# First layer-norm roots on GpSimd, bias rounding off VectorE, and half tiles at two stage changes

## The edit

The first roots (three Newton steps in place of four) are computed by GpSimd as soon as the variances are there, ahead of its low parts; the roots of x of the later batches, on GpSimd already, also take three steps. The turns without a reader ahead of the first context tile go from 10 to 22, and the bias loads are issued later. Row statistics go straight into their last place. The roots ahead of the first product take three steps. The first four tiles of the first product are made in two halves of 256 columns, the first half behind two of the four turned tiles of x. The rounding of both biases goes from VectorE to GpSimd. The first hidden tile is quantised and cast in two halves. The w1 statistics go from slots 10 and 12 to 12 and 14, and two of the last additions of b2 are made one sequence earlier.

```diff
@@ -112,7 +112,7 @@
-    w1_stats_at = {at: n - n % 4 + 2 * (n % 4) for at, n in w1_table(10, 12).items()}
+    w1_stats_at = {at: n - n % 4 + 2 * (n % 4) for at, n in w1_table(12, 14).items()}
     w1_round_at = w1_table(13, 15, UN + 1, UN + 3)
@@ -601,16 +607,21 @@
-            def newton(b, part):
+            def newton(b, part, ready=None):
...
                 if part == 0:
-                    pool.wait_ge(x_vars, b)
-                for n in range(2):
+                    pool.wait_ge(x_vars, b + 1)
+                for n in range(2 - part):
                     own.link(pool, pool.tensor_tensor(t, y, y, ALU.mult))
...
                     own.link(pool, pool.tensor_tensor(t, t, three_halves[:, :], ALU.add))
-                    own.link(pool, pool.tensor_tensor(y, y, t, ALU.mult))
+                    last = pool.tensor_tensor(y, y, t, ALU.mult)
+                    if ready is None or part == 0:
+                        own.link(pool, last)
+                    else:
+                        last.then_inc(ready, 1)
@@ -659,6 +670,8 @@
+            newton(0, 0)
+            newton(0, 1, roots_ready)
             for n in "qv":
@@ -671,8 +684,32 @@
             pool.partition_all_reduce(g_xall, g_xmax, P, bass.bass_isa.ReduceOp.max).then_inc(xmax_all, 1)
+            def round_bias(dst, b_, s_, n):
+                ra, rb, rc = rnd_a[:, 0:n], rnd_b[:, 0:n], rnd_c[:, 0:n]
+                big, magic = float(1 << 22), 1.5 * float(1 << 23)
+                own.link(pool, pool.tensor_tensor(ra, ra, b_, ALU.mult))
+                own.link(pool, pool.tensor_scalar(rb, ra, big, -big, ALU.min, ALU.max))
+                own.link(pool, pool.tensor_tensor(ra, ra, rb, ALU.subtract))
+                own.link(pool, pool.tensor_scalar(rc, rb, magic, None, ALU.add))
+                own.link(pool, pool.tensor_scalar(rc, rc, magic, None, ALU.subtract))
+                own.link(pool, pool.tensor_tensor(ra, ra, rc, ALU.add))
+                return pool.tensor_tensor(dst, ra, s_, ALU.mult)
+            pool.wait_ge(bias_scales, 1)
+            pool.wait_ge(small2_in, 32)
+            round_bias(b1q[:, :], b1_c[:, :], s1[:, :], FT).then_inc(b1_rounded, 1)
+            pool.tensor_copy(wide[:, :, :], s_w2[:, :].unsqueeze(2).to_broadcast([P, KT, P])).then_inc(wide_ready, 1)
             pool.wait_ge(hmax_ready, 1)
             pool.partition_all_reduce(g_hall, g_hmax, P, bass.bass_isa.ReduceOp.max).then_inc(hmax_all, 1)
+            pool.wait_ge(bias_scales, 2)
+            own.link(pool, round_bias(b2_c[:, :], b2_c[:, :], scale2_c[:, :], KT))
+            pool.wait_ge(row_turned, 1)
+            pool.tensor_copy(wide[:, :, :], b2_c[:, :].unsqueeze(2).to_broadcast([P, KT, P])).then_inc(wide_ready, 1)
@@ -827,8 +864,8 @@
-                if number >= TT:
-                    pe.wait_ge(x_placed, number - 1)
+                if number >= TT + 2:
+                    pe.wait_ge(x_placed, number - 3)
                 turn_tile(xqb, number % TT, x_bank(number), number, x_bf16, x_turned)
@@ -853,7 +890,7 @@
                 if use == ("C", 0):
-                    idle_turns(10, banks[:, 5, 0:P])
+                    idle_turns(22, banks[:, 5, 0:P])
                 if n >= 8:
@@ -908,24 +945,43 @@
                 turn_w2(n)
-                idle_products(4 if n < W2_AHEAD - 1 else 14, banks[:, 0, :])
+                idle_products(4 if n < W2_AHEAD - 1 else 8, banks[:, 0, :])
             pe.wait_ge(work_done, ALL_OTHERS)
...
             pe.wait_ge(w1_placed, FT)
-            for t in range(TT):
-                turn_x(t)
-                if t % 2 == 1:
-                    idle_products(3, banks[:, 0, :], w1T)
+            def half_product(f, i):
+                for k in range(KT):
+                    mm = pe.matmul(banks[:, f, cut(i, S // 2)], w1T[:, k, cut(f)], xqT[:, k, cut(i, S // 2)],
+                                   start=(k == 0), stop=(k == KT - 1))
+                return mm
+            turn_x(0)
+            turn_x(1)
+            idle_products(2, banks[:, 3, :], w1T)
+            pe.wait_ge(x_placed, 1)
+            pe.wait_ge(x_odd_placed, 1)
+            half_product(0, 0)
+            turn_x(2)
+            half_product(1, 0)
+            turn_x(3)
+            half_product(2, 0)
+            half_product(3, 0)
+            pe.wait_ge(x_placed, 2)
+            pe.wait_ge(x_odd_placed, 2)
             def first_product(n):
-                pe.wait_ge(x_placed, n * TT + TT)
+                if n > 0:
+                    pe.wait_ge(x_placed, n * TT + TT - 2)
                 for f in range(FT):
...
                         pe.wait_ge(acc1_taken, n * FT + (f - 3))
-                    for k in range(KT):
-                        mm = pe.matmul(banks[:, f % 4, :], w1T[:, k, cut(f)], xqT[:, k, cut(n % 2, S)],
-                                       start=(k == 0), stop=(k == KT - 1))
+                        for k in range(KT):
+                            mm = pe.matmul(banks[:, f % 4, :], w1T[:, k, cut(f)], xqT[:, k, cut(n % 2, S)],
+                                           start=(k == 0), stop=(k == KT - 1))
+                    else:
+                        mm = half_product(f, 1)
                     mm.then_inc(acc1_ready, 1)
@@ -944,7 +1000,7 @@
             turn_row(0)
-            idle_products(14, banks[:, 6, :], w2T)
+            idle_products(12, banks[:, 6, :], w2T)
             pe.wait_ge(acc1_taken, B * FT)
@@ -954,12 +1010,17 @@
                 for f in range(FT if k < B - 1 else FT - LAST_TILES):
-                    pe.wait_ge(hq_ready, k * FT + (f + 1))
+                    if k == 0 and f == 0:
+                        pe.wait_ge(hq_half, 1)
+                    else:
+                        pe.wait_ge(hq_ready, k * FT + (f + 1))
                     for t in range(TT):
+                        if k == 0 and f == 0 and t == 2:
+                            pe.wait_ge(hq_ready, 1)
                         mm = pe.matmul(sum_bank(k, t), hq[:, (k * FT + f) % HQ, cut(t)], w2T[:, f, :],
...
                     mm.then_inc(hq_used, 1)
-                    if k == 0 and f == 9:
+                    if k == 0 and f == 11:
                         turn_row(1)
@@ -1056,11 +1117,11 @@
-            with nc.allow_non_contiguous_dma(reason="512 biases, once"):
-                for col, vec in ((bk_c, bk), (bq_c, bq)):
-                    act.dma_start(col[:, :], vec.rearrange("(c p) -> p c", p=P)).then_inc(small_in, 16)
             for n, use in enumerate(before_loop):
+                if use == ("C", 0):
+                    with nc.allow_non_contiguous_dma(reason="512 biases, once"):
+                        for col, vec in ((bk_c, bk), (bq_c, bq)):
+                            act.dma_start(col[:, :], vec.rearrange("(c p) -> p c", p=P)).then_inc(small_in, 16)
                 if use == ("K", 0):
@@ -1162,6 +1223,13 @@
                         act.wait_ge(hq_ready, k * FT + (f - 3))
+                    if k == 0 and f == 0:
+                        act.activation(h8[:, 0, 0:S // 2], tile[:, 0:S // 2], ACT.Relu, bias=h_bias[:, 0:1],
+                                       scale=h_scale[:, 0:1]).then_inc(h8_half, 1)
+                        act.activation(h8[:, 0, S // 2:S], tile[:, S // 2:S], ACT.Relu, bias=h_bias[:, 0:1],
+                                       scale=h_scale[:, 0:1]).then_inc(h8_ready, 1)
+                        continue
                     act.activation(h8[:, f % 4, :], tile, ACT.Relu, bias=h_bias[:, f:f + 1],
@@ -1200,7 +1268,8 @@
                 yf = y.bitcast(F32)
-                for _ in range(4):
+                for _ in range(3):
                     link(dve.tensor_tensor(t, yf, yf, ALU.mult))
@@ -1220,8 +1289,7 @@
                 link(dve.tensor_scalar(rs_v[:, :], mean_var[:, :, 1], LN_EPS, None, ALU.add))
-                if not (isinstance(b, int) and b == 0):
-                    root_guess(rs_v[:, :], rs_y[:, :], rs_mh[:, :]).then_inc(x_vars, 1)
+                root_guess(rs_v[:, :], rs_y[:, :], rs_mh[:, :]).then_inc(x_vars, 1)
@@ -1245,14 +1313,14 @@
                     dve.tensor_tensor_reduce(tile, bank, tile, 1.0, -LARGE, ALU.add, ALU.max,
-                                             res_max[:, i:i + 1]).then_inc(work_done, 1)
-            def row_stats(i, done):
+                                             x1_max[:, b * TT + i:b * TT + i + 1]).then_inc(work_done, 1)
+            def row_stats(b, i, done):
...
                 carry_waits(2 + UN + 2 * i)
-                dve.bn_aggr(res_mv[:, i, :], res_stats[:, i, :]).then_inc(x1_ready, 1)
+                dve.bn_aggr(x1_mean_var[:, b * TT + i, :], res_stats[:, i, :]).then_inc(x1_ready, 1)
@@ -1325,7 +1393,7 @@
-                    inverse_root(rs_v[:, :], rs_y[:, :], rs_mh[:, :], rs_t[:, :])
+                    dve.wait_ge(roots_ready, 1)
                     for t in range(TT):
@@ -1341,12 +1409,6 @@
                     take(use, count(before_loop[:n], SPLIT), n, early_bank(n), 0, 0)
```

(74 more changed lines are left out.)

## The computation

```python
x = x + xattn(layernorm(x), ctx, ctx, Wq, bq, Wk, bk, Wv, bv, Wo, bo)   # band of 128 keys
x = x + ffn(layernorm(x), w1, b1, w2, b2)
# ffn: both layers quantise their input with one scale for the whole tensor
def quant_act_uint8(x):
    s = max(max(x), 1e-8) / 255
    return clip(round(x / s), 0, 255) * s, s
def quant_linear(x, w, b):
    xq, s_in = quant_act_uint8(x)
    wq, s_w = quant_weight_int8_perchannel(w)
    bq = round(b / (s_in * s_w)) * (s_in * s_w)
    return xq @ wq.T + bq
h = relu(quant_linear(x, w1, b1))      # 512 -> 2048
y = quant_linear(h, w2, b2)            # 2048 -> 512
```

## Baseline

| what | value |
|---|---|
| median of three runs | 917.61 us |
| profiled execution | 918.19 us, span 916.4 us |
| PE / DVE / ACT / POOL busy | 96% / 79% / 61% / 47% |
| PE busy, granted clock in 0 to 20 us | 15.12 us, 0.91 |
| PE busy, granted clock in 20 to 40 us | 15.40 us, 0.91 |
| PE busy, granted clock in 40 to 60 us | 18.85 us, 1.00 |
| PE busy in 60 to 560 us | 488.48 us |
| PE busy in 600 to 640 us | 35.81 us |
| one 128x4 operation on GpSimd (rs_t, rs_y) | 200 ns, 28 of each kind |
| VectorE has the first variances (rs_v) | 14.17 us |
| GpSimd starts its first low part | 19.46 us |
| first product of the network starts | 672.27 us |
| first tile of the first pass taken by DVE | 673.35 us |
| last tile of the first pass taken by DVE | 794.53 us |

### Its profile

The page is one execution under the profiler, slowest core; times in us unless marked ns, Lnnn a source line. Parts: engine busy times, 40 slices in busy tenths (PEclk is TensorE's granted clock), DMA queues, the critical chain, the costliest instruction groups (busy, mean ns, idle before and its releaser), DMA issues.

```text
span 916.4 us, 19585 instructions
## 1 busy us (share of the span) xinstructions
PE 877.0 (96%) x6860; PEld 596.4 (65%) x6860; DVE 728.3 (79%) x2225; ACT 560.1 (61%) x1703; POOL 434.4 (47%) x485
## 2 busy tenths in 40 slices
PE   7899999999999999999999999998999999999997
PEld 7677767777777777776777777775755544444443
DVE  5667678878778888887987887876678888788898
ACT  4556656665565656656665665766567533299983
POOL 2447755874875677586577668655600000000001
PEclk9999999999999999999999999999999999999999
DMA  9500210130222212032032021006356666779973
GB/s 305 178 1 2 93 59 24 59 139 24 71 92 70 70 64 88 25 104 93 24 117 93 14 68 62 13 25 232 103 167 236 241 222 224 253 253 334 348 273 115
DMA packets 49425, 114.00 MB, mean 124 GB/s; under 512 B 8112, under 2 KB 8112, under 8 KB 48304
## 3 DMA queue, kind: packets, MB, share of 16 engines
q1 hardware_dynamic: 48272, 112.75, 35.5%
q10 hardware_dynamic: 1056, 0.00, 0.1%
HBM read 77.61 MB, written 35.13 MB: 123 GB/s over the span
## 4 chain that ended last, share of the span: by engine, by line
PE 59%; DVE 22%; issue 10%; ACT 7%; DMA 1%; POOL 1%; SPq 0%; ACTq 0%; DVEq 0%
PE banks L694 19%; PE banks L927 12%; PE banks L959 11%; PE banks L799 5%; ACT probs L1019 4%; PE banks L788 4%; PE banks L818 4%; DVE neg_max L1279 3%; DVE banks L1266 3%; PE banks L735 3%; DVE pT L1288 2%; DVE banks L1274 2%; DVE res_stats L1253 1%; DMA c_nat<-in_ctx 1%; PE banks L825 1%
## 5 line engine op out<-in xcount | busy, mean ns | idle before, releaser
L626 POOL TENSOR_TENSOR pT<-pT,sides_T 128x512 f32<-128x512 f32 x128 | 165.5, 1293 | 127.5 <-ACT pT L1029 126.1
L1019 ACT ACTIVATE probs<-banks,neg_max 128x128 f32<-128x128 f32 x512 | 181.3, 371 | 38.5 <-DVE neg_max L1279 35.9
L635 POOL TENSOR_TENSOR probs<-probs,recip 128x512 f32<-128x512 f32 x128 | 134.2, 1058 | 68.6 <-DVE recip L1284 68.0
L1266 DVE COPY_PREDICATED banks<-below,banks 128x256 f32<-128x256 int32 x256 | 96.7, 423 | 73.8 <-issue 73.3
L1029 ACT COPY pT<-banks 128x512 f32<-128x512 f32 x128 | 75.1, 587 | 111.3 <-PE banks L799 111.3
L927 PE MATMUL banks<-xqT,w1T 128*128 128x512 bf16 x512 | 117.2, 379 | 0.0
L959 PE MATMUL banks<-w2T,hq 128*128 128x512 bf16 x492 | 106.7, 379 | 1.9 <-DVE hq L1519 1.9
L1019 ACT ACTIVATION_READ_ACCUMULATOR probs<-banks,neg_max 128x1 f32 x512 | 107.4, 210 | 0.0
L1279 DVE TENSOR_REDUCE neg_max<-banks 128x2 f32<-128x256 f32 x256 | 95.8, 416 | 0.0
L818 PE MATMUL banks<-pT,v 128*32 128x128 f32 x2048 | 82.9, 279 | 12.6 <-DVE pT L1288 11.5
L1288 DVE TENSOR_TENSOR pT<-banks,sides_T 128x512 f32<-128x512 f32 x128 | 87.1, 680 | 4.3 <-ACT pT L1029 4.0
(11 more groups left out here) (179 smaller groups left out, 2003.7 us busy)
## 6 DMA issues: line engine op xcount, KB each, us to landing
h_groups<-ring SPq DMA_DIRECT2D x14, 768.0 KB, 3.8
c_nat<-in_ctx SPq DMA_DIRECT2D x8, 1024.0 KB, 7.4
x_rows<-res SPq DMA_DIRECT2D x32, 256.0 KB, 2.0
x_in<-x_rows SPq DMA_DIRECT2D x32, 256.0 KB, 4.0
x_res<-x_rows SPq DMA_DIRECT2D x32, 256.0 KB, 4.8
h_groups<-ring SPq DMA_DIRECT2D x14, 512.0 KB, 2.9
x_nat<-in_x SPq DMA_DIRECT2D x8, 768.0 KB, 4.9
res<-in_x SPq DMA_DIRECT2D x24, 256.0 KB, 3.7
```

What stands on the lines that cost most here:

```text
L626: pool.tensor_tensor(pT[:, 2, :].rearrange("p (h q) -> p h q", h=HG), pT[:, 0, :].rearrange("p (h q) -> p h q", h=HG), sides_T[:, 1, :].un ...
L635: pool.tensor_tensor(probs[:, r, :, :], probs[:, r, :, :], recip[:, r, :].unsqueeze(2).to_broadcast([P, HG, P]), ALU.mult).then_inc(probs_ ...
L1019: last = act.activation(probs[:, r, h, :], score_bank[h][:, n * 2 * P:n * 2 * P + P], ACT.Exp, scale=-1.0, bias=neg_max[:, r, h:h + 1], ac ...
L1266: last = dve.copy_predicated(four[:, :, 0, :], below[:, :].bitcast(I32).unsqueeze(1).to_broadcast([P, 2, P]), four[:, :, 1, :])
```

## Timing with the edit

Change in run time: -1.3%.

The changed kernel takes 906.78 us (median of four runs, 906.16 to 909.00) against 918.13 us for the kernel before, timed beside it (median of four runs, 917.10 to 920.22): ratio 0.9874, interval 0.9857 to 0.9891, or 11.35 us less by the medians. Its profiled run is the slowest of the four, 909.00 us with a span of 907.3 us.

What follows compares the result with a forecast made beforehand. TensorE was taken to bound almost the whole kernel. Opening 5.7, first product 1.9 and second product 1.3 us sum to 8.9 us; less half a microsecond handed on, about 909.2 us, between 906 and 912.5 us.

Steps and rivals of the forecast that it cites:

- the extra turns: Opening: more unread turns bridge the wait for the context, whose 16 turns took 3.35 us; only 0.6 us counted.
- the half tiles of the second pass: Start of the second product: making the first hidden tile in halves brings 0.4 us.
- the place of the first roots: Opening: roots on GpSimd before its low parts remove TensorE's 3.66 us wait; about 1.5 us more from turns without idle time.
- the half microsecond taken off at the end: Whole sum: half a microsecond deducted from the 8.9 us for what is handed on as another wait.
- The w1 statistics: Attention batches: statistics only change slots; TensorE's 11.5 us of waits for pT may move either way; counted 0.
- the strongest way that I named to the other side: Slots 12 and 14: w1 reductions delay pT eight times by 1.1 us, giving back 8.8 us, ending at about 918 us.
- The start of the first product: First product: shorter root chain, copies and a subtraction gone, 1.0 us; half tiles replacing unread products, 0.9 us.
- The start of the second product: Second product: waits for hq lose about 0.9 us behind the rounding of b2; halves bring 0.4 us.
- The tail: End of the kernel: held by the last sums, so counted 0.

## Review

### Why the prediction was right

The time was forecast at 909.2 us against 917.61, 8.4 us less; it fell by 11.35 us, to 906.78, inside the range of 906 to 912.5 but near its edge. (Beside the changed kernel the kernel before took 918.13 us and not 917.61, hence 11.35 and not 10.8.) The main cause was seen. Two gains of 2.1 and 2.0 us had no term or one of zero, a gain of 0.3 us was taken as zero, and the extra turns and the half tiles of the second pass were counted as gains that the runs do not show.

**The main cause is the place of the first roots: right.** In the kernel before, the chain of small VectorE operations, four of which took 1.2 us instead of 0.16 beside GpSimd's low parts, kept TensorE idle for 3.66 us and let its clock fall to the lower level behind it. On GpSimd the roots are ready at 17.2 us, before the low parts, and the wait is 0.4 us. The kernel before with the opening's changes alone took 913.75 us against 918.03, and its trace led by 5.0 us from the first slot to the end. With the roots alone put back on VectorE, the changed kernel took 910.73 us against 906.78; its TensorE waited 4.08 us for the normalised x, turned at the slow clock (3.65 us for 16 turns) and had none of the opening's lead. I had 3.66 us for the wait, about 1.5 for the clock and 0.6 for the extra turns: 5.7 us against 4.3 by medians and 4.7 to 5.3 in the five traces with the whole opening. What the sum did not have is a wait handed on, which the half microsecond taken off at the end was too small for: VectorE's four normalisations of x now run beside GpSimd's low parts, 4.87 us instead of 1.92, and in all five traces TensorE waits 1.1 us for the low part of the turned x that VectorE makes behind them, a wait that the kernel before does not have.

That VectorE is held beside GpSimd agrees with the Trainium skill, SBUF — State Buffer, section "Who interferes with whom": the port pair that the two engines share is an exclusive lock, which one instruction holds to its end. The rows here agree with it: 0.16 us for such an operation alone and 1.16 to 1.22 us for several beside a low part.

**The extra turns: not what keeps the clock up.** I counted 0.6 us for extra unread turns that would have the context turned at full clock. The turns of the context did go from 3.35 to 1.91 us, more than was counted, but the unread turns were not needed for it. With 10 turns instead of 22 the kernel took 907.01 us, 0.2 us more and within scatter, and turned the context in 1.96 us, at full clock, as its wait for the context was 1.31 us and not 2.67. The context landed at 13.07 us there and at 13.77 in the kernel before, and at 12.5 to 13.1 us in every kernel with the late bias loads; those loads, to which the prediction gave no term, are the likely reason, but no run has them alone.

**The w1 statistics: taken as zero, and worth 2.1 us.** The reductions of w1 went from slots 10 and 12 of a batch to 12 and 14. I had listed TensorE's 11.5 us of waits for pT, the turned probabilities, and said that they could move either way. In slot 10 the reduction (1.21 us) and its two small followers held up VectorE's pT of the next slot, for which TensorE waited 0.95 us in each of batches 4, 5 and 6; in slots 12 and 14 there is room. With slots 10 and 12 put back, the changed kernel took 908.91 us, 2.1 us more, and had the 18 waits of the kernel before again in place of 15; its lead over these batches shrank by 0.2 us where that of the changed kernel grew by 2.2. In batch 3 nothing was won: a wait of 1.1 us went and one of 1.2 us came. The row that told this was in the profile before, one wait of 0.95 us at the same slot of each batch; I had gone by the sum alone. The same rows answer the strongest way that I named to the other side, that the moved reductions would delay pT by up to 1.1 us eight times: the waits became fewer, and one of 1.2 us is all that slots 12 and 14 brought.

**The rounding of b1, the first bias of the network: a step that the prediction left out, worth 2.0 us.** It lay on VectorE in the middle of the first pass, where VectorE is 87% busy (52.08 of 60 us), and the sum has no term for it, as if slack took its 2.4 us up. But it is one block, the next quantised x stands behind it, and TensorE waited 1.8 us for the casts made from that. With the rounding of b1 back on VectorE the changed kernel took 908.75 us, 2.0 us more, waited 1.8 us for these casts again, and its lead no longer grew at that place, by the 1.92 us of every trace with the rounding on GpSimd. These are the rows of the kernel before in which the block stands, from its wide copy to the cast of x behind it, with ScalarE's idle time of 3.83 us:

```profile
749.31 0.42 DVE L1481 COPY wide<-s_w 128x512 f32<-128x512 f32 x1
...
751.45 0.17 DVE L1476 TENSOR_TENSOR b1q<-rnd_a,s 128x16 f32<-128x16 f32 x1
751.66 0.55 DVE L1427 TENSOR_SCALAR xq<-x_in,x_mean_var,n_a 128x512 uint8<-128x512 f32 x1
...
752.24 0.62 ACT L1040 CAST xqb<-xq 128x512 bf16<-128x512 uint8 x1 [3.83 <-DVE xq L1427]
...
PE banks L825 <- ACT xqb L1040: 1.8, 1, 1.8
```

**The start of the first product: right.** I counted 1.0 us for the shorter chain of the roots ahead of it and 0.9 for making its first tiles in halves. Between the traces of before and after the lead goes from 5.90 us at the last pT to 6.97 at the first quantised x, 1.07 us for the chain, and to 7.62 at the eleventh tile, 0.65 us for the halves and the unread products beside them. The same two steps stand in every trace with these changes; no run has one of them alone.

**The start of the second product: near in size, in part by another mechanism, and with a risk in it.** I counted 0.9 us for the rounding of b2 taken off VectorE and 0.4 for the first hidden tile in halves. In four traces this stage won 0.6 to 1.1 us; with the rounding of b2 back on VectorE and the halves in place it lost 0.35 us (908.40 us in all). So the rounding is worth about 1.4 us there when GpSimd is in time, and the 0.4 us of the halves are not there: ScalarE takes 0.60 and 0.58 us for two halves against 0.81 for the whole tile, and the second tile is cast 0.3 us later. What I had not seen either is that GpSimd comes back only 8.7 to 11.5 us after its reduction over partitions; in the changed kernel's own trace that was too late, TensorE waited 1.5 us for the row that GpSimd widens, and the stage lost 0.74 us.

**The tail: taken as zero, 0.3 us won.** In the traces, the two additions of b2 that now come a sequence earlier let VectorE begin the last outputs 0.6 us sooner; 0.34 us of that was left at the last one.

By medians, the opening (4.3), the statistics (2.1), b1 (2.0) and b2 (1.6) make 10.0 of the 11.35 us. The start of the first product and the tail, which were not run apart, are 1.7 and 0.3 us in the traces, and 1.35 us are left for them by medians; the medians of these runs do not settle half a microsecond. Of the 11.35 us, some 4.1 us came from two moves that the sum counted as nothing. That the time still lies inside the range is owed to the width of the range, and not to having seen them.

### What to carry to other kernels

Look at the waits of the bounding engine slot by slot and not by their sum: a wait of the same length at the same place of every batch names a block that can be moved to a slot with room. An engine at 87% busy had no slack for a block of 2.4 us, since the next tile's input stood behind it; ask what waits for the instruction behind the block. Splitting a first tile helps whoever waits for its first half and delays all that stands behind the second, as ScalarE began the second tile 0.99 us behind the first instead of 0.72. And before a term rests on one trace, as my forecast of 0.3 to 0.9 us won by putting b2 back did (1.6 us lost by medians), see whether the same rows repeat in a second run.

### What the runs showed of the hardware

GpSimd stood idle behind a reduction over partitions before its next ordinary operation: 8.66, 8.80, 9.08, 9.94 and 11.45 us behind the second reduction, where VectorE had the inputs ready after 1.1 us, and 6.75 to 7.55 us behind the first, where they were ready after 3.8 us, 3.0 to 3.8 us before the start. The profile names no instruction and no wait there. The Trainium skill, GPSIMD Engine Reference, section "2.1 Instruction dispatch", tells of a load of code of about 6 us at the first call of a freshly loaded kernel that shows in no profile row; here the time stands behind the reduction, ahead of an ordinary operation, and is 7.5 to 10.3 us from ready inputs behind the second reduction and 3.0 to 3.8 us behind the first; whether it is the same thing no run here shows.

A wait of 2.12 us around 115 us, the same in all kernels, was followed by the lower clock of TensorE in the traces of the changed kernel, of the one with the roots back and of the one with b2 back, for 1.55 us each, and not in the five others with the same wait. Behind a wait of 4.08 us the clock was low for longer (16 turns in 3.65 and 16 in 3.10 us) than behind 3.66 us (2.84 and 2.76 us).
